# Feed-forward stage behind cross-attention: two first norms in one operation, the middle norm's inverse deviation on the output, 64-row pairs on TensorE

## The edit

- The two norms in front of the up projection become one operation: var(z) = var/(var + eps) is put in closed form, so rstd = (var (1 + eps) + eps^2)^-0.5 is applied to y directly, and z and its statistics are gone.
- The middle norm subtracts only the mean (`neg_mean`) ahead of the down projection. Its inverse deviation, with the scale of w2 folded into the variance (`inv_sq`), multiplies the output of the down projection.
- Transposes of `gm` and the bias matmuls of the up projection use 64 rows at a time, one half of the array's rows each; the bias parts are held in both halves.
- Leads and lags become shorter, `hn` has four buffers instead of two, `rstd` four, and the order of the stages inside each `feed` and the slots of the first turns are changed.

```diff
@@ -82,15 +82,18 @@
 TILES = 2 * QT
 TILES_ALL = B * QT
-Y_LEAD, Z_LEAD, HN_LEAD, H_LEAD, PARTS_LEAD, YB_LEAD = 5, 4, 3, 2, 1, 3
-STATS_LAG, NORM_LAG, TURN_LAG, DOWN_LAG, OUT_LAG = 1, 2, 3, 4, 5
+Y_LEAD, HN_LEAD, YB_LEAD, H_LEAD = 4, 3, 3, 2
+TURN_LAG, DOWN_LAG, OUT_LAG = 2, 3, 3
 STORE_LAG = 3
 PAIRS = B // 2
-FEED_AT = {(STEPS - 1, 11): -5, (STEPS - 1, 13): -4, (STEPS, 1): -3, (STEPS, 5): -2, (STEPS, 6): -1, (STEPS, 7): 0,
-           (STEPS, 8): 1, (STEPS, 12): 2, (STEPS + 1, 0): 3}
-FEED_LATER = range(4, TILES_ALL + OUT_LAG)
+FEED_AT = {(STEPS - 1, 8): -4, (STEPS - 1, 12): -3, (STEPS, 5): -2, (STEPS, 6): -1, (STEPS, 9): 0,
+           (STEPS, 10): 1, (STEPS + 1, 0): 2}
+FEED_BESIDE_AT = {**{at: f for at, f in FEED_AT.items() if f != 1}, (STEPS, 13): 1}
+FEED_LATER = range(3, TILES_ALL + OUT_LAG)
 def step(at):
...
@@ -335,7 +339,9 @@
                 then(dve.tensor_tensor(b1_parts[:], b1_scaled[:], b1_hi[:].bitcast(F32), ALU.subtract))
                 dve.tensor_copy(b1_parts[0:1], b1_hi[0:1].bitcast(F32)).then_inc(b1_made, 1)
                 then(dve.tensor_scalar(weights.two_ones[:], ones[:], 0.0, None, ALU.mult))
-                dve.tensor_copy(weights.two_ones[0:2], ones[0:2])
+                for h in range(HALVES):
+                    dve.tensor_copy(weights.two_ones[h * DH:h * DH + 2], ones[h * DH:h * DH + 2])
+                dve.tensor_tensor(weights.inv_sq[:], w_scale[:, 1:2], w_scale[:, 1:2], ALU.mult)
                 dve.wait_ge(shifted, 1)
                 dve.scalar_tensor_tensor(weights.shift_row[:], n2_ps[:, 0:D], w_mean[:, 1:2], b2_row[:],
                                          ALU.mult, ALU.add)
...
@@ -579,7 +589,8 @@
                 for dst, src in ((g1_sb[:], g1), (n1_sb[:], n1), (g2_row[:], g2.unsqueeze(0).partition_broadcast(P))):
                     sp.dma_start(dst, src).then_inc(vec_in, 16)
                 sp.wait_ge(b1_zeroed, 1)
-                sp.dma_start(b1_parts[0:2].bitcast(F32), b1_kept).then_inc(b1_in, 16)
+                for h in range(HALVES):
+                    sp.dma_start(b1_parts[h * DH:h * DH + 2].bitcast(F32), b1_kept).then_inc(b1_in, 16)
             def body(at):
                 b, q = at
...
@@ -665,30 +676,29 @@
             pool.affine_select(out=ident[:], in_=ident[:], compare_op=ALU.not_equal, fill=1.0, base=0,
                                pattern=[[-1, P]], channel_multiplier=1).then_inc(ident_ready, 1)
             pool.memset(half[:], -0.5).then_inc(half_set, 1)
-            pool.memset(half4[:], -0.5).then_inc(half4_set, 1)
+            pool.memset(half2[:], -0.5).then_inc(half2_set, 1)
             pool.wait_ge(half_set, 1)
             def feed(f):
-                if tile_ok(f, NORM_LAG):
-                    k = f - NORM_LAG + 1
-                    if k == 1:
+                if f == -Y_LEAD:
+                    pool.wait_ge(half2_set, 1)
+                    for kind, m in TILES_IN:
+                        pool.wait_ge(tile_split[kind, m], B)
+                    pool.tensor_scalar(b1_parts[:], mask_raw[:], 0.0, 0.0, ALU.mult, ALU.mult).then_inc(b1_zeroed, 1)
+                if tile_ok(f, 0):
+                    if f == 0:
                         pool.wait_ge(vec_in, 48)
-                    pool.wait_ge(gn_ready, k)
-                    wait_for(pool, g_turned, k - 2)
-                    pool.tensor_tensor(gm[:, (k - 1) % 2], gn[:, (k - 1) % 2], g2_row[:], ALU.mult).then_inc(gm_ready, 1)
-                if stats_ok(f):
-                    if f == -Y_LEAD:
-                        pool.wait_ge(half4_set, 1)
-                        for kind, m in TILES_IN:
-                            pool.wait_ge(tile_split[kind, m], B)
-                        pool.tensor_scalar(b1_parts[:], mask_raw[:], 0.0, 0.0, ALU.mult, ALU.mult).then_inc(b1_zeroed, 1)
-                    pool.wait_ge(vared, stats_done(f))
-                    pool.tensor_tensor(rstd[:, f % 2], var[:, f % 2], half4[:, 0:3], ALU.pow).then_inc(rstded, 1)
-                if tile_ok(f, -PARTS_LEAD):
-                    x = f + PARTS_LEAD
+                    pool.wait_ge(gn_ready, f + 1)
+                    wait_for(pool, g_turned, f - 1)
+                    pool.tensor_tensor(gm[:, f % 2], gn[:, f % 2], g2_row[:], ALU.mult).then_inc(gm_ready, 1)
+                if tile_ok(f, -H_LEAD):
+                    x = f + H_LEAD
                     pool.wait_ge(h_hi, x + 1)
                     pool.tensor_tensor(ht_lo[:, x % 2], ht[:, x % 2], ht_hi[:, x % 2].bitcast(F32),
                                        ALU.subtract).then_inc(h_lo, 1)
+                if stats_ok(f):
+                    pool.wait_ge(vared, stats_done(f))
+                    pool.tensor_tensor(rstd[:, f % 4], var[:, f % 2], half2[:], ALU.pow).then_inc(rstded, 1)
                 if tile_ok(f, -YB_LEAD):
                     x = f + YB_LEAD
                     v, t = x // QT % 2, x % QT
...
@@ -920,6 +930,23 @@
                         feed(FEED_AT[step(at), s])
             def feed(f):
+                if tile_ok(f, 0):
+                    if f == 0:
+                        pe.wait_ge(exped, STEPS * SLOTS)
+                        pe.wait_ge(b1_in, 32)
+                    wait_for(pe, gelued, f - 1)
+                    for h in range(HALVES):
+                        rows = slice(h * DH, (h + 1) * DH)
+                        pe.matmul(f_ps[:, f % 2, h * 512:(h + 1) * 512], weights.two_ones[rows],
+                                  b1_parts[rows, h * 512:(h + 1) * 512], start=True, stop=False)
+                    pe.wait_ge(h_lo, f + 1)
+                    for c in range(DC):
+                        for part_of_h in (ht_hi, ht_lo):
+                            for h in range(HALVES):
+                                last = pe.matmul(f_ps[:, f % 2, h * 512:(h + 1) * 512], part_of_h[:, f % 2, c],
+                                                 t1[:, c, h * 512:(h + 1) * 512], start=False,
+                                                 stop=c == DC - 1 and part_of_h is ht_lo)
+                    last.then_inc(up, 1)
                 if tile_ok(f, TURN_LAG):
                     x = f - TURN_LAG
                     if x == 0:
...
@@ -928,7 +955,9 @@
                     pe.wait_ge(gm_ready, x + 1)
                     wait_for(pe, g_lo, x)
                     for c in range(HC):
-                        last = pe.transpose(g_ps[:, c], gm[:, x % 2, c * P:(c + 1) * P], ident[:])
+                        for h in range(HALVES):
+                            rows = slice(h * DH, (h + 1) * DH)
+                            last = pe.transpose(g_ps[:, h, c], gm[rows, x % 2, c * P:(c + 1) * P], ident[rows, rows])
                     last.then_inc(g_turned, 1)
                 if tile_ok(f, -H_LEAD):
                     x = f + H_LEAD
...
@@ -937,23 +966,8 @@
                     pe.wait_ge(hn_ready, x + 1)
                     wait_for(pe, h_taken, x)
                     for c in range(DC):
-                        last = pe.transpose(h_ps[:, c * P:(c + 1) * P], hn[:, x % 2, c * P:(c + 1) * P], ident[:])
+                        last = pe.transpose(h_ps[:, c * P:(c + 1) * P], hn[:, x % 4, c * P:(c + 1) * P], ident[:])
                     last.then_inc(h_turned, 1)
-                if tile_ok(f, 0):
-                    if f == 0:
-                        pe.wait_ge(exped, STEPS * SLOTS)
-                        pe.wait_ge(b1_in, 16)
-                    pe.wait_ge(h_lo, f + 1)
-                    wait_for(pe, gelued, f - 1)
-                    for c in range(DC):
-                        for part_of_h in (ht_hi, ht_lo):
-                            for h in range(2):
-                                pe.matmul(f_ps[:, f % 2, h * 512:(h + 1) * 512], part_of_h[:, f % 2, c],
-                                          t1[:, c, h * 512:(h + 1) * 512], start=c == 0 and part_of_h is ht_hi, stop=False)
-                    for h in range(2):
-                        last = pe.matmul(f_ps[:, f % 2, h * 512:(h + 1) * 512], weights.two_ones[:],
-                                         b1_parts[:, h * 512:(h + 1) * 512], start=False, stop=True)
-                    last.then_inc(up, 1)
                 if tile_ok(f, DOWN_LAG):
                     x = f - DOWN_LAG
                     if x == 0:
...
@@ -1051,23 +1065,17 @@
                         round_tile(at, kind, m)
                     if burst and valid(at, dt):
                         take_chunk(at, dt, gt, jt)
-                    if (step(at), s) in FEED_AT:
-                        feed(FEED_AT[step(at), s])
+                    if (step(at), s) in FEED_BESIDE_AT:
+                        feed(FEED_BESIDE_AT[step(at), s])
             def feed(f):
-                if tile_ok(f, NORM_LAG):
-                    x = f - NORM_LAG
-                    if x == 0:
-                        act.wait_ge(scored, STEPS * SLOTS)
-                    act.wait_ge(gbiased, x + 1)
-                    wait_for(act, gm_ready, x - 1)
```

(141 more changed lines are left out.)

## The program it belongs to

```python
def _layernorm(x, eps=1e-5):                 # no gain, no bias
    return (x - mean(x)) / sqrt(var(x) + eps)

x = x + cross_attention(_layernorm(x), ctx_1024, ...)
x = x + ffn(_layernorm(x), ...)

def ffn(x, ln1_g, ln1_b, w1, b1, ln2_g, ln2_b, w2, b2):
    h = layer_norm(x, ln1_g, ln1_b)          # a second norm, width 256
    h = h @ ternary_quant(w1).T + b1         # hidden 1024
    h = gelu(h)
    h = layer_norm(h, ln2_g, ln2_b)          # the middle norm, width 1024
    return h @ ternary_quant(w2).T + b2
```

## Where the time went without the edit

| | |
|---|---|
| median of 3 runs | 1962.98 us (1957.06 to 1965.42) |
| profiled execution, its own time | 1961.16 us |
| its span | 1959.4 us |
| TensorE matmul busy over the span | 96% |
| DVE, ACT, GpSimd busy over the span | 73%, 72%, 78% |
| stretch 1840 to 1860 us, busy of 20 us: PE, DVE, ACT, GpSimd | 20.00, 19.73, 14.10, 17.53 |
| granted TensorE clock there | 1.00 |
| chain of waits from 1750 us on: DVE g_stats, DVE gt_lo, issue, DVE z, DVE out_sb | 17.1%, 13.6%, 7.1%, 6.2%, 6.1% |

### One profiled run, no edit

One profiled execution on the slowest core, in us unless ns is written; L12 is line 12 of the kernel. 1 busy time (PEld: TensorE's weight loads), 2 busy tenths in 40 slices (PEclk: granted clock), 3 DMA queues, 4 the chain that ended last, 5 costly groups with the idle time before them and its releaser, 6 DMA issues.

```text
span 1959.4 us, 58847 instructions
## 1 busy us (share of the span) xinstructions
PE 1880.4 (96%) x23772; PEld 1422.9 (73%) x23772; DVE 1436.9 (73%) x2946; ACT 1412.8 (72%) x2495; POOL 1524.1 (78%) x1403
## 2 busy tenths in 40 slices
PE   2899999999999999999999999999999999977998
PEld 2777777777777777777777777777777777746887
DVE  4567777777777767777777777777668767777997
ACT  2677877787777777777777777777778777745775
POOL 1677888778877887788778877787789887656886
PEclk8899999999999999999999999999999999998999
DMA  5532434233333434332433332343434332201111
GB/s 159 129 71 67 118 85 105 70 95 88 98 85 98 107 80 112 86 95 74 107 85 100 86 102 68 91 107 89 102 98 107 80 94 69 72 7 38 52 43 33
DMA packets 151592, 168.85 MB, mean 86 GB/s; under 512 B 77814, under 2 KB 100598, under 8 KB 151068
## 3 DMA queue, kind: packets, MB, share of 16 engines
q1 hardware_dynamic: 151276, 164.97, 33.0%
q0 software_dynamic: 48, 0.13, 0.1%
HBM read 63.33 MB, written 17.83 MB: 41 GB/s over the span
## 4 chain that ended last, share of the span: by engine, by line
PE 85%; DVE 10%; issue 1%; POOL 1%; DMA 1%; ACT 1%; POOLq 0%; SPq 0%; DVEq 0%
PE m_ps L786 28%; PE m_ps L856 23%; PE s_ps L840 18%; PE t_ps L824 14%; DVE g_stats L1232 2%; DVE gt_lo L1247 1%; PE s_ps L841 1%; DVE z L1184 1%; DVE out_sb L1201 1%; DVE f_var L1243 1%; PE m_ps L915 1%; DVE s_ps L1145 1%; DVE y_stats L1225 0%; DVE hn L1184 0%; DVE gbias L1252 0%
## 5 line engine op out<-in xcount | busy, mean ns | idle before, releaser
L747 POOL TENSOR_SCALAR probs<-probs,rinv 128x1024 f32<-128x1024 f32 x512 | 597.5, 1167 | 303.5 <-DVE rinv L1152 299.0
L1145 DVE CUSTOM_DVE_ANT_0 s_ps<-s_ps,mask_bias 128x1024 f32<-128x1024 f32 x512 | 630.4, 1231 | 147.6 <-PE s_ps L841 133.9
L1046 ACT ACTIVATE probs<-s_ps,low 128x1024 f32<-128x1024 f32 x512 | 568.9, 1111 | 1.0 <-DVE low L1145 1.0
L856 PE MATMUL m_ps<-pt,v_sb 128*64 128x512 f32 x2048 | 471.1, 602 | 0.0
L840 PE MATMUL s_ps<-k_hi,q_both 64*128 64x512 f32 x1024 | 443.2, 433 | 4.6 <-POOL k_lo L752 2.8
L841 PE MATMUL s_ps<-k_hi,q_both 64*128 64x512 f32 x1024 | 443.3, 433 | 0.0
L1114 DVE COPY pt<-t_ps 128x512 f32<-128x512 f32 x512 | 350.2, 684 | 104.1 <-PE t_ps L824 98.0
L824 PEld LDWEIGHTS t_ps<-ident,probs 64*128 64x128 f32 x8192 | 311.4, 138 | 114.7 <-issue 109.3
L824 PE MATMUL t_ps<-ident,probs 64*128 64x64 f32 x8192 | 344.1, 223 | 8.8 <-DVE pt L1114 5.5
L1017 ACT ACTIVATE pt<-t_ps 128x512 f32<-128x512 f32 x512 | 305.9, 598 | 59.1 <-PE m_ps L856 43.6
L856 PEld LDWEIGHTS m_ps<-pt,v_sb 128*64 128x64 f32 x2048 | 136.7, 137 | 261.9 <-issue 261.5
(11 more groups left out here) (141 smaller groups left out, 3911.9 us busy)
## 6 DMA issues: line engine op xcount, KB each, us to landing
q_both<-q_both SPq DMA_DIRECT2D x128, 256.0 KB, 3.7
wq_both<-wq_both SPq DMA_DIRECT2D x64, 256.0 KB, 4.8
wk_both<-wk_both SPq DMA_DIRECT2D x128, 128.0 KB, 3.1
wv_both<-wv_both SPq DMA_DIRECT2D x64, 256.0 KB, 4.2
raw_w<-in_wq SPq DMA_DIRECT2D x32, 256.0 KB, 4.9
raw_w<-in_wk SPq DMA_DIRECT2D x32, 256.0 KB, 4.4
raw_in<-in_ctxT SPq DMA_DIRECT2D x32, 256.0 KB, 4.5
raw_w<-in_wv SPq DMA_DIRECT2D x32, 256.0 KB, 3.5
```

The source lines that it names most:

```text
L747: pool.tensor_scalar(tile, tile, rinv[:, t:t + 1], 1.0, ALU.mult, ALU.mult).then_inc(normed, 1)
L856: last = pe.matmul(out, now[:, g, 2 * j + r], chunk, start=j == 0, stop=j == QT - 1)
L1046: act.activation(probs[:, t % (2 * QT)], s_ps[:, t % 2], ACT.Exp, bias=low[:, t:t + 1], scale=-1.0, accum_out=rowsum[:, t:t + 1]).then_inc ...
L1145: dve.tensor_tensor_reduce(out=tile, in0=tile, in1=bias, scale=1.0, scalar=LARGEST, op0=ALU.add, op1=ALU.min, accum_out=low[:, s:s + 1]).t ...
```

## Timing with the edit

New time over old: 1.0047, so close to no change.

The changed kernel takes 1969.64 us (median of 8 runs, 1966.82 to 1974.99) against 1959.66 us before in the same measurement: a ratio of 1.0047, 95% interval 1.0034 to 1.0059. It is slower by about half a per cent. The spans of the two profiled executions are 1965.0 and 1959.4 us.

What follows compares the result with a forecast made beforehand. DVE and TensorE set the old feed-forward turn; the new one was put at about 4.9 us, TensorE at 4.85. Steady turns 14 us, drain 5, start 0 to 8 against one later turn: about 19 us less, 1944 us, range 1934 to 1955.

Steps and rivals of the forecast that it cites:

- DVE's turn as a sum of durations: Feed-forward turn on DVE: loses 0.51 + 0.40 + 0.61 us, gains 0.3 us, leaving it near 4.2 us.
- a wait for the power: Middle norm on DVE: its bias's 0.61 us included a wait for the power, and goes away with the bias.
- TensorE's saving: Feed-forward turn on TensorE: 64-row transposes save 0.39 us, the bias pair about 0.2 us, giving 4.85 us.
- The rival named in the prediction: Feed-forward ring over two turns takes 10.9 us, turn stays 5.45 us, kernel 1968 us; no chance of its own given.
- Start and drain: Both ends of the feed-forward: two shorter lags take about 5 us from the drain, a lighter start 0 to 8 us.
- one turn that begins later: Start of the feed-forward: one turn begins later, set against the lighter start's 0 to 8 us.
- the predicted 14 us: Steady feed-forward turns: 27 turns of about 4.9 us save some 14 us.

## Afterwards

### Why the prediction was wrong

**The main cause is one DVE operation issued just behind the start of a GpSimd operation.** The change moved hn, the one norm that is left in front of the up projection, in DVE's order to a place where GpSimd's multiply by g2 has started 0.16 us earlier. There it takes 2.47 us instead of 0.40 us, until the multiply ends, and as DVE works in order its steady turn grows from 5.45 to 6.29 us. The 27 turns from the GELU of tile 4 to that of tile 31 took 169.6 us instead of 148.7 us, 20.8 us more. With hn and the cast ht_hi (the rounded part of h) put ahead of gt_lo (the rest of the down projection's operand), where the multiply has not started, hn took 0.40 us, the same 27 turns 145.4 us, and the kernel 1945.96 us, 0.9925 of the time before. With hn alone moved, ht_hi stood in that place and took 2.24 us, and the kernel stayed at 1969.00 us. With the multiply cut to half its width hn took 1.38 us beside a multiply of 1.39 us. So the place costs, and neither the operation nor the new norm.

The Trainium skill has this rule, on the page "SBUF — State Buffer", section "Who interferes with whom": DVE and GpSimd share a pair of SBUF ports, copies, casts and tensor-scalar operations can need that pair, and of that pair the page says "it's an exclusive lock". The traces agree: tensor-scalar (hn) and cast (ht_hi) were held until 0.15 us behind the end of the multiply, while out_sb, which reads PSUM, took its 0.47 us under a running multiply, as did the statistics y_stats with 0.41 us.

**The step that failed: DVE's turn as a sum of durations.** The prediction took z (the first of the two old norms), its statistics and gbias (the bias of the middle norm) off DVE's 5.45 us and put DVE near 4.2 us, with no term for a wait on GpSimd. The durations were read where hn lay clear of the multiply; that the change's order places hn behind its start was not looked at. The sum by itself was right: the instructions of the changed turn without that wait come to 6.29 - 2.07 = 4.2 us. The sign was there in the trace of before, in two of the rows that were taken off:

```profile
1842.30 0.73 POOL L690 TENSOR_TENSOR ht_lo<-ht,ht_hi 128x256 fp32r<-128x256 f32 x1
...
1842.43 0.61 DVE L1252 SCALAR_TENSOR_TENSOR gbias<-f_mv,f_rstd 128x1 f32<-128x1 f32 x1
...
1842.98 0.74 POOL L699 TENSOR_TENSOR yb<-y_in,shift_row 128x256 f32<-128x256 f32 x1
...
1843.37 0.51 DVE L1184 TENSOR_SCALAR z<-y_in,f_mv,f_rstd 128x256 f32<-128x256 f32 x1
```

In every steady turn gbias ended within 0.03 us of the end of GpSimd's ht_lo; in the last two turns, with no GpSimd operation beside it, it took 0.14 us. The prediction called its 0.61 us a wait for the power, but by the rows the power had ended 0.10 us before gbias began. z ended about 0.15 us behind GpSimd's yb and took 0.51 us, where hn, of the same size, took 0.40 us. And f_var, the addition of eps to three variances, a tensor-scalar operation of 0.20 us in the steady turns, took up to 1.92 us in the last turns, where the multiply runs beside it.

**TensorE's saving was mis-sized.** The prediction credited 0.39 us a turn to the 64-row transposes, from the attention, and 0.2 us, for which it names no row, to the bias pair, and so put TensorE at 4.85 us. With hn out of the way TensorE filled a turn of 5.39 us. With the transposes back on 128 rows the turn was 5.48 us, so in pairs they save 0.08 us (5.392 against 5.476). With the bias on 128 rows as well it was 5.33 us, so the bias pair costs 0.14 us (5.476 against 5.332). The two parts together slow the turn by 0.06 us. Each of these turns is read from one trace; of the measured times only the step of the bias pair, 1949.70 against 1944.19 us, is clear of the noise.

The saving inside a pair is lost, or partly lost, beside it. In the means of the traces over 1800 to 1900 us, from start to start, the 64-row transposes take 0.65 instead of 0.87 us, and the up projection ahead of them and the transposes of hn behind them take 0.14 us back. The bias pair takes 0.43 instead of 0.47 us, and the down projection ahead of it (2.07 instead of 1.97 us) and the up projection behind it (1.97 instead of 1.87 us) take 0.20 us more together, of which the transposes give 0.02 us back. So each border between 64-row and 128-row work cost 0.05 to 0.11 us. Behind the bias pair the weights of the up projection came 0.24 us late. In the attention many 64-row operations follow one another, and the price read there held no change of form. The page "TensorEngine Tiling (Array Packing)" of the Trainium skill says under "Key Properties" that a change of tiling mode drains TensorE; the late weights agree with it, but no run here separates a drain from other reasons for the late load. No run has the 64-row transposes without the bias pair.

**The rival named in the prediction did not occur.** It was a ring over two turns from the shorter lags, with a turn of 5.45 us and 1968 us in all; that time is near the measured 1969.64 us by chance, since the mechanism is another, with a turn of 6.29 us. With hn moved the same lags gave 5.39 us, and with no 64-row work 5.33 us; TensorE, busy 20.00 of 20 us and alone on the chain of waits, sets both. Whether the ring would bind below that was not tried.

**Start and drain were mis-sized in the kernel's favour.** The prediction gave the drain 5 us and the start 0 to 8 us, against one turn that begins later. By the traces the GELU of tile 4 started 11.7 us earlier and the drain was 3.5 us shorter. These 15.2 us are why a loss of 20.8 us shows as only 5.6 us. What in the earlier turns brings the 11.7 us was not tested.

That the kernel with hn and ht_hi moved comes to 1945.96 us, near the predicted 1944 us, is luck too. Against the trace of before its 27 turns saved 3.3 us and not the predicted 14 us, and its start and drain 12.1 us.

### What to carry to other kernels

A duration read from a trace holds only beside the same neighbours: when a change reorders an engine, check for each DVE cast or tensor-scalar operation between SBUF tensors what GpSimd runs at its new place, and put it into a stretch in which GpSimd's long operations are known not to run. An operation that is longer than its like and ends together with a GpSimd operation is the sign to look for. A saving of 64-row pairs on TensorE is to be priced with the 128-row work beside it; a lone pair between such work can cost more than it saves.

### What the runs showed of the hardware

- A tensor-scalar of 128 x 256 f32 from SBUF to SBUF took 0.40 us alone, 2.47 us when issued 0.16 us after the start of a GpSimd multiply of 2.49 us, and 1.38 us behind one of 1.39 us. A cast of the same size took 0.28 us alone and 2.24 us when issued 0.29 us after the start of a multiply of 2.38 us. All three ended 0.15 us behind the multiply's end, and the profile shows the wait as busy time of DVE.
- A scalar-tensor-tensor of 128 x 1 between SBUF tensors (gbias) took 0.14 us alone and 0.61 us beside a GpSimd subtraction that had started 0.13 us earlier. Tensor-scalars of 128 x 1 (neg_mean) kept their 0.15 us beside a GpSimd addition (yb) in the kernel with hn and ht_hi moved; one of 128 x 3 (f_var) took up to 1.92 us beside the multiply.
- A cast issued 0.04 us ahead of the multiply was not held (0.28 us), and the multiply beside it took 2.49 us instead of 2.38 us.
- Two bias matmuls of 512 columns on 64 rows each took 0.43 us from their start to the next matmul on 128 rows; two on 128 rows, one after the other, took 0.47 us. With the pair, the 128-row work ahead of it and behind it took 0.20 us longer.
